# Rotary factors applied to raw projections in PSUM, norm applied last, stacks copied within SBUF, fewer scores, and another order

## The edit

The cosine and sine products are both taken by VectorE from the raw projections in PSUM; GpSimd (or VectorE, where the list says /D) adds them, and the multiplication by `rn` comes last, ahead of the transpose. The bf16 parts are copied from SBUF to the stacks without DRAM; for that the columns of the main q and k weights are sorted by dimension on the host. Maxima of query tile 1 leave out key tile 0, and exponentials of key tile 0 leave out queries 192 to 255, both scores of rows that this core does not need, or keys that it masks. The list states the PSUM bank (@) and the engine (/A ScalarE, /D VectorE, /P GpSimd) of steps; all of it is in another order. The first input tile comes with the identity in a transfer of its own, the constants come last, and the weights of the second layer are loaded at `load` steps. Semaphores are counted per engine and kind.

```diff
+def first_key(I):
+    return 0 if I > 1 else P
 def first_query(J):
-    return max(PAD, P * J)
+    return LATE if J == 0 else max(PAD, P * J)
+LATE = 2 * P
-NMU, NEU = 10, 11
+NMU, NEU = 9, 9
+J_ORDER = [1, 0, 2, 3]
...
+FREE = {"xcopy": "D", "v": "A", "wT": "A", "pv": "A", "add": "P", "norm": "P", "weights": "P", "mcopy": "D",
+        "tables": "P", "mscale": "P", "rows": "P", "mqkv": "A", "ropeT": "A", "centre": "A"}
...
+        def norm(eng, st):
             _, n, w = st
-            l, t = tile_of(n)
-            i, b = t - TILE0, n % 2
-            eng.wait_ge(s_tab, 3 * (l + 1))
-            eng.wait_ge(s_qkn, 2 * n + w + 1)
+            b, hs = n % 2, slice(FH * w, FH * w + FH)
+            eng.wait_ge(s_rn, n + 1)
+            eng.wait_ge(*ready("sum", n, w))
+            eng.tensor_tensor(qk[:, b, hs, :], qk[:, b, hs, :],
+                              rn[:, b, hs].rearrange("p (h a) -> p h a", a=1).to_broadcast([P, FH, FD]), ALU.mult)\
+                .then_inc(made_by("qk", n, w), 1)
...
-            def spill_out(w, p, ready):
-                sp.wait_ge(ready, w + 1)
+            def stacks(w, p, sem_, n):
+                sp.wait_ge(sem_, n)
                 c0 = FIRST_COL[w]
-                sp.dma_start(spill[w, p, :, :, c0:T].rearrange("d h n -> h d n"), part[:, w, p, c0:T])\
-                    .then_inc(s_spill[w][p], 16)
...
                 for r_, term in enumerate(TERMS):
                     if term[w] == p:
-                        sp.dma_start((stq, stk)[w][MD * r_:MD * (r_ + 1), :, :], spill[w, p, :, :, c0:T])\
+                        sp.dma_start((stq, stk)[w][MD * r_:MD * (r_ + 1), :, :], part[:, w, p, c0:T])\
                             .then_inc(s_stk, 16)
...
-                    dve.tensor_tensor(
-                        qkn[:, b, hs, :], bank(("qkv", n, w), 0).rearrange("p (h d) -> p h d", h=FH),
-                        rn[:, b, hs].rearrange("p (h a) -> p h a", a=1).to_broadcast([P, FH, FD]),
-                        ALU.mult).then_inc(s_qkn, 1)
-                elif kind == "cos":
+                elif kind == "rope":
                     _, n, w = st
...
-                    dve.tensor_tensor(qk[:, b, hs, :], qkn[:, b, hs, :],
+                    dve.tensor_tensor(qk[:, b, hs, :], raw.rearrange("p (h d) -> p h d", h=FH),
                                       rt[:, l, 2 * w, i:i + 1, :].to_broadcast([P, FH, FD]), ALU.mult)\
-                        .then_inc(s_rc, 1)
...
+                    dve.tensor_tensor(
+                        rs[:, b, hs, :].rearrange("p h (a d) -> p h a d", a=2),
+                        raw.rearrange("p (h a d) -> p h a d", h=FH, a=2)[:, :, ::-1, :],
+                        rt[:, l, 2 * w + 1, i:i + 1, :].rearrange("p h (a d) -> p h a d", a=2)
+                        .to_broadcast([P, FH, 2, FD // 2]), ALU.mult).then_inc(s_rope[w], 1)
```

More of the change, by code:

```diff
@@ L116, in max_units @@
     h = GH * g
-    return ([([h + i], 3) for i in range(4)] + [([h + i], 2) for i in range(4)]
-            + [([h, h + 1], 1), ([h + 2, h + 3], 1)])
+    return [([h + i], 3) for i in range(4)] + [([h + i], 2) for i in range(4)] + [([h, h + 1, h + 2, h + 3], 1)]
 def exp_units(g):
     h = GH * g
-    return ([([h + i], 0) for i in range(4)] + [([h + i], 1) for i in range(4)]
+    return ([([h + i], 1) for i in range(4)] + [([h, h + 1], 0), ([h + 2, h + 3], 0)]
             + [([h, h + 1], 2), ([h + 2, h + 3], 2), ([h, h + 1, h + 2, h + 3], 3)])
+def first_key(I):
+    return 0 if I > 1 else P
@@ L145 @@
[L145 to L163, removed]
-"""
[L167 to L173, removed]
@@ new lines @@
+sums 1, mqkv 0@0, add 0 0, rope 1 0, add 0 1, norm 0 0, mqkv 1@2, log 1, norm 0 1, mqkv 2@1, qkv 1 2@4, split 0,
+ropeT 0 0@3, qkv 2 0@0, ropeT 0 1@1, qkv 2 1@5, rope 1 1, newton 1, add 1 0, v 1, norm 1 0, add 1 1/D, norm 1 1,
+rope 2 0, rope 2 1, sums 2, score 0 1@2, split 1, bias 0@3, ropeT 1 0@1, ropeT 1 1@6, add 2 1, add 2 0, qkv 2 2@4,
+log 2, newton 2, exp 0 1, load 2, score 1 0@0, norm 2 0/D, norm 2 1, weights 0 1, bias 1@5, tables 1 0, score 1 1@1,
+mmax 0 0@6, exp 1 0, ropeT 2 0@3, weights 1 0, ropeT 2 1/D@2, mmax 0 1@5, mmax 0 2@0, exp 1 1, wT 0 1@6,
@@ new lines @@
+weights 1 1, score 2 0@3, score 2 1@2, v 2, mmax 0 3@5, exp 2 0, wT 1 0@0, wT 1 1/D@1, pv 0@6, tables 1 1,
+weights 2 0/D, mmax 0 4@4, mmax 0 5@5, rows, mmax 0 6@3, exp 2 1, pv 1@0, weights 2 1, fold 0, mmax 0 7@1,
+mmax 0 8@6, wT 2 0@4, wo 0 0@5, wT 2 1@2, mmax 1 0@3, mmax 1 1@0, centre 0 0@1, pv 2@4, var 0 0@6, mmax 1 2@5,
+mmax 1 3@2, wo 0 1@3, rstd 0 0@0, mmax 1 4@1, fold 1, mmax 1 5@6, centre 0 1/D@4, mlp 0 0 0@5, mlp 0 0 1@2,
+mlp 0 0 2@3, var 0 1@0, mmax 1 6@1, w2 0 0@6, mmax 1 7@4, mmax 1 8@5, rstd 0 1@2, qkv 3 0@3, qkv 3 1@0, qkv 3 2@1,
@@ new lines @@
+mpv 0 3, newton 5, mexp 1 2@2, add 5 0, norm 5 0/D, add 5 1/D, mexp 1 3@4, norm 5 1/D, exp 3 1, weights 3 1,
+score 4 0@5, mexp 1 4@3, mexp 1 5@6, exp 4 0, mcopy 0, mexp 1 6@1, mexp 1 7@2, ropeT 5 0/D@4, score 4 1@0,
+weights 4 0/D, mpv 1 0, ropeT 5 1@3, exp 4 1, mexp 1 8@6, wT 3 1@4, qkv 5 2@5, wT 4 0@1, weights 4 1, score 5 0@2,
+exp 5 0, score 5 1@3, exp 5 1, wT 4 1/D@0, weights 5 0, pv 3@6, weights 5 1, mpv 1 1, v 5, mden 0@4, mscale 0,
+pv 4@1, mpv 1 2, mpv 1 3, wT 5 0@0, wo 1 0@2, mcopy 1/A, wT 5 1@3, mden 1@6, centre 1 0@5, pv 5@1, mscale 1/D,
@@ new lines, with parse @@
+var 1 0@4, outx 0@0, wo 1 1@2, out0 0, centre 1 1@3, rstd 1 0@5, outx 1@1, var 1 1@6, mlp 1 0 0@4, mlp 1 0 1@2,
+rstd 1 1@3, mlp 1 0 2@5, out0 1, mlp 1 1 0@6, mlp 1 1 1@4, mlp 1 1 2@2, out 0, out 1
+"""
+def parse(text):
+    steps, engine, bank = [], {}, {}
+    for words in text.replace("\n", " ").split(","):
+        words, _, b = words.strip().partition("@")
+        words, _, e = words.partition("/")
+        kind, *numbers = words.split()
+        st = (kind, *map(int, numbers))
+        steps.append(st)
+        if e:
+            engine[st] = e
+        if b:
+            bank[st] = int(b)
+    return steps, engine, bank
@@ L196 @@
+BANKS = 7
+CENTRE, DEN = range(2)
 IDENTB, CAUS, CAUST, WIN1, WINE, WINF = range(6)
@@ L238, in constants, with build, by @@
     rope = rope[:, C0:].reshape(4, NTW, P, FD).transpose(2, 0, 1, 3)
[L239 to L245, removed]
-    for st in steps:
[L247 to L254, removed]
+    return np.eye(P, dtype=np.float32), f32.transpose(1, 0, 2), bf16_bits(m).transpose(1, 0, 2), rope, bf16_bits(stack_rows)
+def build(nc, x_first, x_rest, x_rows, Wqkv, wqkv, small, rope, layers, tail, consts, masks, stack_rows, out):
+    steps, engine_of, bank_of = parse(ORDER)
+    def by(st):
+        return engine_of.get(st, FREE.get(st[0]))
+    before, nth, count, last_in = {}, {}, {}, {}
+    for st in steps:
+        if st[0] in FILLS:
+            nth[st] = count.get(st[0], 0)
+            count[st[0]] = nth[st] + 1
+            before[st] = last_in.get(bank_of[st])
+            last_in[bank_of[st]] = st
+    value, made = {}, {}
+    for st in steps:
+        kind, key, n = {"add": "sum", "norm": "qk", "weights": "wn"}.get(st[0], st[0]), st[1:], 1
+        if kind not in ("xcopy", "v", "wT", "pv", "sum", "qk", "wn", "mcopy", "tables", "mscale", "ropeT", "mqkv", "centre"):
+            continue
+        if kind == "xcopy":
+            n = len(X_RUNS[st[1]])
+        elif kind == "tables":
+            n = 3
+        elif kind == "ropeT":
+            kind, key, n = ("kT", st[1:2], 1) if st[2] else ("qT", st[1:2], 2)
+        elif kind == "mqkv":
+            kind, key = ("part0", st[1:]) if st[1] < 2 else ("mv", ())
+        elif kind == "centre":
+            kind = "cen"
+        e = by(st)
+        made[kind, e] = made.get((kind, e), 0) + n
+        value[(kind, *key)] = kind, e, made[kind, e]
     with ExitStack() as ctx:
@@ L372, in build, with ready, made_by @@
         s_pset = sem("pool_prologue")
+        s_made = {k: sem("_".join(k)) for k in made}
+        def ready(*what):
+            kind, e, n = value[what]
+            return s_made[kind, e], n
+        def made_by(*what):
+            return s_made[value[what][:2]]
+        s_rope = {w: sem("rope_" + "qk"[w]) for w in range(2)}
         done = {k: sem("pe_" + k) for k in list(count) + ["out0", "out"]}
@@ L427, in build, with bank, emptied @@
         s_out = sem("stored")
[L429 to L435, removed]
+        def bank(st):
+            return ps[:, bank_of[st], :]
+        def emptied(st):
+            kind, a = st[0], st[1] if len(st) > 1 else 0
+            chunks = NCK * a + st[2] + 1 if kind in TAIL else 0
             if kind == "xT":
-                return s_xT, sum(len(X_RUNS[g]) for g in range(a + 1))
+                return [ready("xcopy", a)]
@@ L473, in last_read, with wait_emptied, filled @@
             assert kind == "outx"
-            return s_yo, a + 1
-        def wait_emptied(eng, st, i):
-            was = before[st + (i,)]
-            if was:
-                eng.wait_ge(*last_read(was))
-        def filled(st, i):
```

(218 more changed lines are left out.)

477 lines of the change are left out of this document (196 added, 281 removed).

## The program it belongs to

```python
# x (4, 512, 128)
xn = layernorm(x)
return x + attn(xn) + ffn(xn)

def attn(x):                       # 8 heads of 16, causal
    q, k, v = split(x @ Wqkv)
    s = q @ k.T / 4 + head_scale * (q[:3] . dir) * (k[:3] . dir)
    return (softmax(causal(s)) @ v) @ Wout

def ffn(x):                        # two layers, 8 heads of 64
    for l in range(2):
        q, k, v = split(shift_token(x) @ wqkv[l])
        q, k = l2norm(q) * q_scale[l], l2norm(k) * k_scale[l]
        q = q * cos * scale + rotate_half(q) * sin * scale
        k = k * cos / scale + rotate_half(k) * sin / scale
        x = x + local_attention(q * 8, k, v) @ wo[l]     # window 64 and the one before
        h = layernorm(shift_token(x)) * lg[l] + lb[l]
        a, g = split(h @ w1[l] + b1[l])
        x = x + (a * gelu(g)) @ w2[l] + b2[l]
    return x
```

## Baseline

| What | Value |
|---|---|
| Times of three runs | 120.8, 120.78, 121.9 us (median 120.8) |
| Span of the profiled execution, slowest core | 118.9 us (cores: 117.1 to 118.9) |
| TensorE busy | 96.8 us (81%) |
| VectorE busy | 91.9 us (77%) |
| ScalarE busy | 67.9 us (57%) |
| GpSimd busy | 55.8 us (47%) |
| The longest wait of TensorE | 6.3 us, for the first normalized tile |

### Profiler output for the unedited kernel

How to read it: one execution, slowest core, us unless ns; L and a number is a source line. 1 busy time by engine, 2 the same in 40 slices (tenths; PEclk the granted TensorE clock), 3 DMA queues, 4 the chain that set the end, 5 groups by cost and what they waited for, 6 DMA issues and landing times. The chain is left out here.

```text
span 118.9 us, 2381 instructions; the slowest of 8 cores (117.1 to 118.9 us)
## 1 busy us (share of the span) xinstructions
PE 96.8 (81%) x753; PEld 69.5 (58%) x753; DVE 91.9 (77%) x196; ACT 67.9 (57%) x193; POOL 55.8 (47%) x55
## 2 busy tenths in 40 slices
PE   0068389969365899899999999793969999999991
PEld 0033134545155898688874935541757768978991
DVE  0574988599999866999796999997996798237832
ACT  4004114695482976528507995983979986582420
POOL 4181537776769900357001098395753680221200
PEclk9999955899999599999999999999999999999999
DMA  2999998116297510000000100300000010000002
GB/s 79 205 247 297 325 317 285 47 33 152 57 199 143 135 41 0 6 0 0 0 0 6 45 8 0 77 19 0 0 0 3 0 47 3 0 6 0 0 0 55
DMA packets 5198, 8.43 MB, mean 71 GB/s; under 512 B 855, under 2 KB 3551, under 8 KB 5087
## 3 DMA queue, kind: packets, MB, share of 16 engines
q1 hardware_dynamic: 5187, 8.29, 26.5%
HBM read 6.37 MB, written 0.85 MB: 61 GB/s over the span
## 5 line engine op out<-in xcount | busy, mean ns | idle before, releaser
L1124 PE MATMUL ps<-Wf,xs 128*128 128x512 f32 x36 | 21.2, 699 | 2.3 <-DMA Wf<-in_wqkv 1.3
L551 POOL TENSOR_TENSOR rs<-qkn,rt 128x512 f32<-128x512 f32 x11 | 15.6, 1431 | 11.8 <-DVE qkn L990 11.8
L536 POOL TENSOR_TENSOR qk<-qk,rs 128x512 f32<-128x512 f32 x11 | 16.2, 1487 | 3.3 <-DVE qk L1003 2.7
L833 ACT ACTIVATE pw<-ps,wmx 128x128 f32<-128x128 f32 x40 | 14.1, 372 | 5.0 <-DVE wmx L1023 5.0
L1003 DVE TENSOR_TENSOR qk<-qkn,rt 128x512 f32<-128x512 f32 x12 | 14.8, 1256 | 0.0
L1086 DVE TENSOR_REDUCE mmx<-ps 128x1 f32<-128x512 f32 (+2 forms) x20 | 11.6, 629 | 1.6 <-PE ps L1124 1.6
L1124 PE MATMUL ps<-cb 128*128 128x128 bf16 (+2 forms) x58 | 12.4, 243 | 0.2 <-ACT pw L833 0.2
L818 ACT ACTIVATE sq<-ps 128x512 f32<-128x512 f32 x12 | 7.1, 599 | 9.6 <-PE ps L1124 9.6
L1124 PE MATMUL ps<-kT,bdq 128*128 128x128 f32 x80 | 10.6, 276 | 1.5 <-ACT kT L752 1.5
L1124 PEld LDWEIGHTS ps<-kT,bdq 128*128 128x128 f32 x80 | 10.4, 191 | 2.4 <-ACT bdq L812 1.9
L1124 PEld LDWEIGHTS ps<-Wf,xs 128*128 128x128 f32 x36 | 7.0, 221 | 7.6 <-issue 5.2
(11 more groups left out here) (116 smaller groups left out, 216.3 us busy)
## 6 DMA issues: line engine op xcount, KB each, us to landing
lay<-in_layers SPq DMA_DIRECT2D x2, 789.0 KB, 9.6
ve<-va SPq DMA_DIRECT2D x8, 128.0 KB, 2.9
Wf<-in_wqkv SPq DMA_DIRECT2D x3, 256.0 KB, 6.1
Wf<-in_wqkv SPq DMA_DIRECT2D x1, 768.0 KB, 10.0
stk<-spill SPq DMA_DIRECT2D x6, 128.0 KB, 4.1
stq<-spill SPq DMA_DIRECT2D x6, 96.0 KB, 3.5
rq<-in_rope SPq DMA_DIRECT2D x1, 512.0 KB, 7.9
spill<-part SPq DMA_DIRECT2D x3, 128.0 KB
```

Of the source, the lines that this page charges most:

```text
L536: eng.tensor_tensor(qk[:, b, hs, :], qk[:, b, hs, :], rs[:, b, hs, :], ALU.add).then_inc(s_qk[w], 1)
L551: eng.tensor_tensor(rs[:, b, hs, :].rearrange("p h (a d) -> p h a d", a=2), qkn[:, b, hs, :].rearrange("p h (a d) -> p h a d", a=2)[:, :, ...
L833: act.activation(pw[:, b, w, c, :], src[:, P * c:P * c + P], ACT.Exp, bias=wmx[:, b, k:k + 1], accum_out=wsum[:, b, k:k + 1])\
L1124: return pe.matmul(o, a, b, start=start, stop=stop)
```

## Timing with the edit

| | before | after |
|---|---|---|
| Time, median (range) of four runs | 120.82 us (120.78 to 121.9) | 114.97 us (113.5 to 115.14) |
| Span of the profiled execution, slowest core | 118.9 us | 111.7 us (cores: 106.0 to 111.7) |
| Busy: TensorE, VectorE, ScalarE, GpSimd | 96.8, 91.9, 67.9, 55.8 us | 95.3, 81.8, 66.1, 49.8 us |

The account below looks back on a forecast made before the run. VectorE was taken to hold TensorE back early, with TensorE nearly full from about 42 us. Savings of 2.5 us (first 42 us), 1.5 (second layer) and 1.3 (scores) sum to 5.3: 120.8 - 5.3 = 115.5 us, range 112 to 119.3.

Parts of the forecast that it names:

- The sum, 5.3 us less, 115.5 us: Whole kernel: savings on the path in both layers plus shorter score matmuls total 5.3 us, from 120.8 to 115.5 us.
- 2.5 us in the first 42 us: Before 42 us, where VectorE holds TensorE back: the shorter chain behind the reciprocal norms saves 2.5 us on the path.
- 1.5 us in the second layer: Second layer's projections, where TensorE idles 1.94 us of 78 to 84: 1.5 us saved on the path.
- the arithmetic's chain: Behind the reciprocal norms: norm, product and addition, 3.4 us, become one multiplication of about 1.4 us.
- VectorE's total falls by 2 to 4 us: VectorE's busy time over the kernel: work removed and work added nearly cancel, leaving 2 to 4 us less.
- Norms and products in exchange for two products: VectorE, twelve halves: norm and cosine product (1942 ns) become two products from PSUM (1372 ns), giving back 6.8 us.
- three norms and two more additions: Work newly put on VectorE, at some 1.25 us each, about 6 us.
- short copies, wide maxima and others: VectorE: short copies move to ScalarE and wide maxima fall away, worth 2 to 3 us.
- 1.3 us by the scores left out: 24 score matmuls shorten by about 54 ns each (320 to 256 columns): 1.3 us, all on the path.
- Nothing for the copies within SBUF: Stack transfers: skipping DRAM saves a round trip of some us, but no matmul waited for stacks, so nothing counted.
- The way to a slower kernel: GpSimd becomes the limit in both layers and TensorE's clock stays at half longer: 122.5 us; slower by over 1%, 0.07.

## Afterwards

### Why the time fell, and where the prediction was right or wrong

**The main cause.** The change takes idle time out of TensorE, and it does so by three parts that need one another: the new rotary arithmetic, an order made for it, and stacks that are copied within SBUF. Averaged over the cores, TensorE's idle time fell from 14.4 to 11.8 us ahead of 42 us and from 3.6 to 1.0 us between 66 and 90 us, where the second layer's projections, norms and products run. No part does it alone. The arithmetic alone in the old order gave 118.5 us against 120.6 beside it (ratio 0.984); with the copies within SBUF and the fewer scores added the ratio was still 0.984; the new order with the old arithmetic put back gave 128.9 us. Together they gave 115.0 us (ratio 0.948), so that some 4 of 6 us come only once both are there. Some 3 of these 4 need the copies too: the whole change with the stacks sent through DRAM took 118.0 us (ratio 0.9745). Which of order, banks, engines and input transfers carries the gain was not told apart, and the old arithmetic was tried in the new order in one placing only.

**The sum, 5.3 us less, 115.5 us: right, in part by luck.** 115.0 us were measured, 5.9 us less. But the sum had no term for the order and none for the copies, which are worth some 3 us in it, and none for a new wait for slow copies, whose removal saves another 5 us. These misses have opposite signs.

**2.5 us in the first 42 us: about right** as a net figure, since TensorE's idle time there fell by 2.6 us. It hides a larger gain and a new loss, below.

**1.5 us in the second layer: too small.** The idle time from 66 to 90 us fell by 2.6 us, and from 42 to 66 us by 0.4; these figures are of an execution whose span was 7.2 us shorter than before, 1.3 us more than the medians of the times say. The forecast had the arithmetic's chain as the cause; the chain did shrink (one multiplication of 1.13 us on GpSimd behind the reciprocal norms in place of norm, product and addition), but in the old order that left 2.3 us idle there, against 1.0 in the new. The forecast gave the new order no term.

**VectorE's total falls by 2 to 4 us: wrong.** It fell from 91.9 to 81.8 us, by 10.1. Norms and products in exchange for two products gave 6.2 us (6.8 were forecast). The mis-sized term was the work put on VectorE, three norms and two more additions at some 1.25 us each, 6 us. The norms took 0.85 us each and each of now three additions 0.68, and a sine product of 1.75 us and the length of the one addition that was there (1.58 us) went away, so that the net is 1.1 us. The rest, 5 us, is short copies, wide maxima and others, for which 2 to 3 us were forecast; 2.5 us of it are three normalizations of weights that went to GpSimd, which the forecast counted there and not here.

**1.3 us by the scores left out: right.** Alone in the kernel before they brought 1.4 us (ratio 0.988, 0.982 to 0.994).

**Nothing for the copies within SBUF: the step that failed.** It rested on the waits of the old order, in which no matmul waits for the stacks, and took that for slack. There was next to none: on the slowest core the last stack landed at about 42.7 us (an estimate) and the first maximum began at 42.9. In the old order the copies indeed bring nothing that shows. But the new order puts the first maxima some six us earlier, at 33.4 to 36.8 us on the eight cores, against 41.0 to 42.9 before. With the parts sent through DRAM again TensorE waited 6.7 to 8.8 us for the stacks, and some 3 us of the gain were lost.

**The way to a slower kernel: GpSimd becomes the limit, and the clock stays at half longer. Neither came.** GpSimd's busy time fell from 55.8 to 49.8 us, and the mean granted clock of TensorE rose, from 0.966 to 0.979 over the eight cores. A loss of another kind is there. The copies are on their way while the second layer's weights are loaded. They take up to 8.2 us, TensorE is idle 0.3 to 4.3 us for the last of them, and on the four cores that waited 1.9 us or more the granted clock was then 0.50 to 0.55 from 36 to 39 us (0.50 is the lower of its two levels, 1.2 of 2.4 GHz); those are the four cores that ended last. On the other four it was 1.00 there. With these weights moved to the front the copies took 3.1 to 5.2 us, the wait was 0.5 us at most, and the kernel took 109.5 us. With the first four maxima put back behind the first attention output it was 111.8 us. The two together were not tried.

### What to carry to other kernels

Price a change of arithmetic and a change of order as a pair: here one alone gave a third of the gain, a worse placing of the same products lost 2 us, and the other alone lost 8. When an order moves a reader of a transfer forward, a wait that was not there before becomes the thing to look for, on every core and not only in the mean. Here the best remedy was to take other transfers out of its way: it saved 5 us, and moving the reader back 3.

### What the runs showed of the hardware

**A product with one input in PSUM is steady, one with both in SBUF is not.** The same 128x512 product on VectorE took 673 to 692 ns in all 24 cases after, when one input came from PSUM, with GpSimd busy beside it or not, and 677 to 1759 ns in the twelve cases before, with both inputs in SBUF. After, one multiplication with both inputs in SBUF took 1.15 us beside one of GpSimd's, and 0.69 us both times that GpSimd stood idle. The Trainium skill, SBUF — State Buffer, section "Who interferes with whom", says that an instruction of VectorE with at most one SBUF input doesn't contend with GpSimd, outside the modes in which it takes both pairs of ports, and that one with two SBUF inputs does, with a GpSimd instruction that reads SBUF. The trace agrees.

**A scaling can be stretched as well.** VectorE's scaling of the 128x128 key weights took 662 ns before and 2272 ns after on the slowest cores.

```profile
L987 DVE TENSOR_SCALAR Wk<-Wm 128x128 f32<-128x128 f32 x1 | 2.3, 2272 | 0.0
11.37 2.27 DVE L987 TENSOR_SCALAR Wk<-Wm 128x128 f32<-128x128 f32 x1
11.76 1.81 POOL L792 MEMSET bdq<- 128x2048 f32 x1
```

It ended 0.07 us behind GpSimd's clearing of a 128x2048 tile, and on core 7, where it took 1.86 us, 0.08 us behind it. On core 0 it was over before that clearing began and took 0.53 us, beside GpSimd's rotary tables.

**The spread over the cores is a wait and the clock.** All eight cores do the same work, and they ended between 106.0 and 111.7 us:

```profile
core 0: 110.4 us, clock 0.985
core 2: 106.0 us, clock 1.000
core 3: 111.7 us, clock 0.954
```

Core 2 never lost the clock and waited 0.92 us for the stacks. Core 0 was level with it until both waited; its first maximum came 3.4 us later, for its copies landed later, and at the end it was 4.4 us behind. So most of its loss is the wait, and some 1 us is the clock behind it. Core 3 was 2.2 us behind ahead of the wait (its clock was 0.53 from 15 to 18 us, where core 2 had 1.00), waited 1.0 us longer, and lost another 2.3 us up to the last matmul of the maxima, at a clock of 0.50 from 36 to 42 us. The time of the program is that of the slowest core. With the weights first the cores ended within 2.4 us of each other, at clocks of 0.984 to 1.000.
